# One low one-hot of every second group made by VectorE instead of ScalarE, in the count stage of a graph network kernel

## What was changed

For the groups with an even number, ScalarE makes only the first three of the four low one-hots. VectorE makes the fourth with one compare of 128 x 125 elements, for the group two ahead, after TensorE has finished the window that used the buffer and before it adds that window to the counts. A new semaphore, `last_lo_ready`, tells TensorE that this one-hot is there.

```diff
+                def made_by_act(s):
+                    return J - 1 if s % 2 == 0 else J
+
                 def distance(g, s):
                     act.wait_ge(lo_ready, v * NG + g + 2)
-                    for j in range(J):
+                    for j in range(made_by_act(s)):
                         last = act.activation(away[s % 3][:, j, :], iota_k[:, 0:LO], ACT.Abs, bias=los[:, j, bass.ds(g, 1)])
...
-                    act.activation(ohl[:, s % 2, :, 0:LO], away[s % 3], ACT.Relu, scale=-1.0, bias=1.0).then_inc(lo_ready, 1)
+                    n = made_by_act(s)
+                    act.activation(ohl[:, s % 2, 0:n, 0:LO], away[s % 3][:, 0:n, :], ACT.Relu, scale=-1.0, bias=1.0).then_inc(lo_ready, 1)
...
-                def window(g, s):
+                def window(g, s, number):
                     pe.wait_ge(lo_ready, v * NG + g + 5)
                     pe.wait_ge(key_ready, v * NG + g + 1)
+                    if s % 2 == 0:
+                        pe.wait_ge(last_lo_ready, v * (NG // 2) + number + 1)
                     pe.wait_ge(win_free, v * NG + g + 1)
...
-                def add_window(g, s, done, base):
+                def last_lo(g):
+                    dve.tensor_scalar(ohl[:, 0, J - 1, 0:LO], iota_k[:, 0:LO], los[:, J - 1, bass.ds(g, 1)], 0.0, ALU.add, ALU.is_equal).then_inc(last_lo_ready, 1)
+
+                def add_window(g, s, done, base, more):
                     dve.wait_ge(win_done, done + 4)
+                    if more and s % 2 == 0:
+                        last_lo(g + 2)
                     dve.wait_ge(win_free, done + 3)
                     a = adj[:, :, bass.ds(base, W)]
                     dve.tensor_tensor(a, a, ps[:, s, 0:KW].rearrange("p (n h) -> p h n", h=HI), ALU.add).then_inc(win_free, 1)

+                last_lo(0)
                 for g in range(AHEAD):
                     one_hots(g, g)
```

More of the change, by code:

```diff
@@ L211, in build @@
         EDGE = [SumSignals(sem, n) for n in ("deg", "hop1", "hop2")]
-        counts_moved, degrees_redone, features_scaled, first_part_made, roots_redone, lo_ready, away_ready, ones_column_set = (sem(n) for n in ("counts_moved", "degrees_redone", "features_scaled", "first_part_made", "roots_redone", "lo_ready", "away_ready", "ones_column_set"))
+        counts_moved, degrees_redone, features_scaled, first_part_made, roots_redone, lo_ready, away_ready, ones_column_set, last_lo_ready = (sem(n) for n in ("counts_moved", "degrees_redone", "features_scaled", "first_part_made", "roots_redone", "lo_ready", "away_ready", "ones_column_set", "last_lo_ready"))
         ident16_made, rel16_made, top_ready, top_moved, one_top_ready, scale_ready = (sem(n) for n in ("ident16_made", "rel16_made", "top_ready", "top_moved", "one_top_ready", "scale_ready"))
@@ L533, in _ @@
                     for s in range(4):
-                        window(i * 4 + s, s)
+                        window(i * 4 + s, s, i * 2 + s // 2)
                 for s in range(2):
-                    window(NQUAD * 4 + s, s)
+                    window(NQUAD * 4 + s, s, NQUAD * 2 + s // 2)
             def add_up_all(S):
@@ L696, in _ @@
             dve.wait_ge(xw_product, 7)
+            dve.wait_ge(ones_column_set, 1)
             dve.sem_inc(win_free, 4)
@@ L720, in _ @@
                             base = bases_of(g, 4)
-                        add_window(g, s % 4, v * NG + g + 1, base[s])
+                        add_window(g, s % 4, v * NG + g + 1, base[s], True)
                 for g in range(4 * STEADY, NG):
@@ L725, in _ @@
                         one_hots(g + AHEAD, (g + AHEAD) % 4)
-                    add_window(g, g % 4, v * NG + g + 1, base)
+                    add_window(g, g % 4, v * NG + g + 1, base, g + 2 < NG)
                 dve.tensor_scalar(keys, keys, -float(KW), None, ALU.add).then_inc(next_windows_set, 1)
```

## The program it belongs to

```python
edge_index = jnp.stack([src, dst])
# layer 0: two hops over the normalised adjacency, with self-loops
deg = segment_sum(ones, col, n)
norm = rsqrt(deg)[row] * rsqrt(deg)[col]
for _ in range(2):
    h = segment_sum(norm[:, None] * h[row], col, n)
x = layernorm(x + relu(h @ W.T + b))
# layer 1: a matrix for each relation, mean over incoming edges
rel_weight = einsum('rb,bio->rio', coeff, basis)
msg = x[src] @ rel_weight[edge_type]
out = segment_sum(msg, dst, n) / max(in_degree, 1)
return layernorm(x + out + x @ self_weight + bias)
```

## The kernel as it stood

| what | before |
|---|---|
| median of 3 runs | 1723.24 us (1722.79 to 1725.23) |
| profiled execution, its own time | 1717.37 us |
| its span in the profile | 1715.4 us |
| busy, VectorE / ScalarE / TensorE, 150 to 300 us | 138.56 / 150.00 / 83.47 us |
| granted TensorE clock, 150 to 300 us | 1.00 of full speed |

### Profiler output for the unedited kernel

How to read it: one execution, slowest core, us unless ns; L and a number is a source line. 1 busy time by engine, 2 the same in 40 slices (tenths; PEclk the granted TensorE clock), 3 DMA queues, 4 the chain that set the end, 5 groups by cost and what they waited for, 6 DMA issues and landing times.

```text
span 1715.4 us, 23974 instructions
## 1 busy us (share of the span) xinstructions
PE 1088.4 (63%) x5728; PEld 893.5 (52%) x5728; DVE 775.9 (45%) x1909; ACT 472.7 (28%) x1396; POOL 886.9 (52%) x829
## 2 busy tenths in 40 slices
PE   4555555554888566666666666666666666666663
PEld 1311111112866366666666666666666666666663
DVE  7799999996666422222222222222222222222223
ACT  1599999994057500000000000000000000000000
POOL 6100000000000077777777777777777777777773
PEclk9899999997999855555555555555555555555555
DMA  3000000002057611111111111111111111111111
GB/s 72 2 0 0 0 0 0 0 0 30 2 172 241 191 25 24 24 25 24 24 25 24 23 25 24 24 24 24 25 24 24 24 24 24 24 24 24 24 24 30
DMA packets 53185, 57.73 MB, mean 34 GB/s; under 512 B 27031, under 2 KB 27034, under 8 KB 53090
## 3 DMA queue, kind: packets, MB, share of 16 engines
q0 software_dynamic: 25856, 26.53, 8.2%
q1 hardware_dynamic: 23969, 29.48, 6.0%
q10 hardware_dynamic: 3327, 1.31, 0.4%
HBM read 30.17 MB, written 26.92 MB: 33 GB/s over the span
## 4 chain that ended last, share of the span: by engine, by line
POOL 34%; issue 27%; ACT 12%; PE 10%; DMA 8%; DVE 4%; ACTq 2%; SPq 1%; POOLq 1%; DVEq 0%
POOL adj L302 34%; PE ps L550 6%; ACT u L367 6%; DMA adj<-table,idx 4%; ACT away L367 3%; DMA table<-u 3%; PE ps L586 2%; ACT u L438 1%; SPq L260 1%; ACTq L367 1%; ACTq L365 1%; ACT u L373 1%; DVE adj L643 1%; PE ps L614 1%; DMA u<-adj 0%
## 5 line engine op out<-in xcount | busy, mean ns | idle before, releaser
L302 POOL DMA_INDIRECT adj<-table,idx x808 | 849.6, 1052 | 247.4 <-issue 234.9
L550 PE MATMUL ps<-adj 128*125 128x64 f32 x3232 | 728.3, 418 | 379.3 <-DMA adj<-table,idx 362.2
L550 PEld LDWEIGHTS ps<-adj 128*125 128x125 f32 x3232 | 693.8, 329 | 413.8 <-DMA adj<-table,idx 203.3
L775 DVE TENSOR_TENSOR adj<-adj,ps 125x128 f32 x202 | 58.3, 289 | 779.8 <-PE ps L550 779.8
L392 ACT CAST idx<-rows 128x4 int32 (+1 forms) x202 | 39.7, 197 | 1044.0 <-PE ps L550 1042.2
L529 PE MATMUL ps<-u 128*128 128x450 f16 x808 | 189.9, 357 | 149.8 <-ACT u L373 140.9
L323 POOL IOTA adj<- 128x250 f32 x1 | 0.3, 346 | 542.8 <-DMA table<-u 542.8
L767 DVE TENSOR_TENSOR adj<-adj,key 128x1000 f32<-128x1000 f32 x202 | 242.1, 1199 | 34.0 <-issue 32.0
L701 DVE TENSOR_SCALAR u<-iota_k,u 128x450 f16<-128x450 f16 x808 | 216.3, 332 | 7.2 <-PE ps L516 7.2
L529 PEld LDWEIGHTS ps<-u 128*128 128x128 f16 x808 | 66.0, 97 | 273.4 <-issue 203.7
L367 ACT ACTIVATE u<-iota_k,u 128x125 f16<-128x125 f16 x540 | 172.7, 413 | 0.9 <-ACTq L362 0.9
(11 more groups left out here) (146 smaller groups left out, 306.5 us busy)
## 6 DMA issues: line engine op xcount, KB each, us to landing
table<-u SPq DMA_DIRECT2D x100, 224.0 KB
adj<-table,idx POOLq DMA_INDIRECT x808, 2.4
table<-u SPq DMA_DIRECT2D x100, 26.0 KB
u<-rel_dram SPq DMA_DIRECT2D x2, 512.0 KB, 6.2
xs<-in_x ACTq DMA_DIRECT2D x1, 700.0 KB
rel_dram<-adj SPq DMA_DIRECT2D x1, 512.0 KB, 3.9
adj<-in_L_gnn_basis ACTq DMA_DIRECT2D x1, 480.0 KB, 7.4
out<-adj SPq DMA_DIRECT2D x1, 364.0 KB
```

What stands on the lines that cost most here:

```text
L302: pool.indirect_dma_start(got[:, s, j, :], None, rows_of, bass.IndirectOffsetOnAxis(ap=idx[:, s, j:j + 1], axis=0)).then_inc(S.got[s], 16)
L550: last = pe.matmul(ps[0:LO, 2 * o + h, 0:D], oh2[:, o, j, h * LO:(h + 1) * LO], got[:, s, j, :], start=(j == 0), stop=(j == J - 1))
L775: dve.tensor_tensor(a, a, ps[0:LO, 2 * s:2 * s + 2, 0:D], ALU.add).then_inc(S.free, 1)
```

## On the chip

Change in run time: +0.41%.

| kernel | median of its runs | ratio to before (95% interval) | count stage |
|---|---|---|---|
| before | 1724.4 us (8 runs) | | 340.1 us |
| changed | 1732.3 us (8 runs, 1728.21 to 1734.83) | 1.0041 (1.0027 to 1.0056) | 351.4 us |

The kernel became slower by 0.4%, about 7 to 8 us. The count stage is taken here from VectorE's first compare to the end of its last add: from 65.06 to 405.17 us in the trace before and from 65.47 to 416.83 us in the trace after, 11.3 us more. The spans of the two traces differ by more (1730.6 against 1715.4 us), but the profiled execution of before, with 1717.37 us, was 7 us faster than the median of its runs, and that of after, with 1732.46, was not.

What follows compares the result with a forecast made beforehand. The prediction took ScalarE and VectorE as equally paced in the count stage; 17 us of extra compares on VectorE, less what 4.8 us of waits hide, add about 15 us, giving 1738 us, range 1731 to 1745.

Steps and rivals of the forecast that it cites:

- The two engines have the same pace, each on its own account.: Count stage: ScalarE needs 6.65 us and VectorE 6.67 us for four groups, VectorE not held back by ScalarE.
- 0.17 us for each of 101 compares: 17 us.: VectorE in the count stage: each extra compare 125 wide costs 0.17 us, between 0.07 and 0.25; 17 us over 101.
- The strongest way to the other side: Count stage: extra compare runs inside 0.49 us of base loads; stage gains about 2%, kernel near 1716 us; faster: 0.06.
- Less what the 4.8 us of waits hide: about 15 us.: Count stage: VectorE's 4.8 us of waits for TensorE hide part of the 17 us, leaving about 15 us.
- All on the path.: End of the count stage: the whole loss of about 15 us lengthens the kernel, since VectorE's last add ends the stage.
- The new semaphore costs TensorE little.: TensorE in the count stage: little cost, as the compare for the second next group is made once its buffer is free.

## Review

### Why the prediction was right

The direction, the range and the cause held: 1738 us was forecast (1731 to 1745), 1732.3 measured. The size held less well: a loss of 15 us was forecast, and 7 to 8 us were measured, near the low end of the range. The main cause of the loss is the time of the extra compare on VectorE, an engine without room for it: its own sequence of compares, base loads (the loads of the window bases into registers) and adds needs 6.62 us for four groups, where most of the count stage ran at 6.67 us before, and 6.92 us with the compare. With that compare alone, into a tile that nobody reads, and ScalarE's work left whole, the kernel took 1734.24 us against 1723.3 us of the kernel before in 24 runs made beside it, and the stage 352.1 us against 340.1.

Point by point:

- **"The two engines have the same pace, each on its own account."** The forecast had both engines at 6.67 us for four groups, with VectorE not held back by ScalarE. That was right to 0.05 us, and not quite as stated. The profile before has ScalarE busy 150.00 of 150 us and the chain of waits running through it alone, while VectorE was busy 138.56 us. From about 148 us on ScalarE did set the pace: of VectorE's 0.49 us of idle time at the base loads, read as loads alone, 0.04 to 0.05 were a wait for ScalarE, as the 0.45 us earlier in the same stage show. With an eighth of ScalarE's one-hot work taken away and nothing given to VectorE, four groups fell from 6.67 to 6.62 us, the stage from 340.1 to 335.8 us and the kernel by 0.31% (0.16 to 0.45%), and no more. What told beforehand that VectorE had hardly any room was not its busy share but what ended its idle time: in the stage 4.8 us were put down to another engine, and 21.1 us to its own base loads. The Trainium skill, page "Perfetto Trace Analysis", section "Identifying the Most-Contended Engine", takes the engine of highest occupancy for the most contended one and says to optimize it first. By that rule ScalarE would have been relieved and the stage shortened; the measurement agrees to 4.3 us of 340 and no further, since the engine at 92% lay directly behind.
- **"0.17 us for each of 101 compares: 17 us."** The price was a little high. Between the kernel with ScalarE's relief alone and the changed kernel, which adds the compare and TensorE's wait for it, the stage grew from 335.8 to 351.4 us: 15.5 us, or 0.154 us for a compare. In a group without base loads it cost 0.16 us (1.68 us for a group, against 1.52). In a group with base loads it cost 0.14 (2.19 us from add to add, against 2.05 with the relief alone): the compare starts after 0.37 us of idle time where the add had started after 0.45, and the add follows it after 0.22 us. The strongest way to the other side that the forecast named, a compare that disappears in the idle time of the loads, is thus real, but it hid 0.08 us of 0.22, and only in every second compare. Against the kernel before, a group with base loads grew by only 0.09 us (2.20 against 2.11), because the wait for ScalarE went with the same change.
- **"Less what the 4.8 us of waits hide: about 15 us."** What came back was sized about right, but the sum was not carried through: 17 less 4.8 is 12.2, and 15 counts only some 2 us of the 4.8. ScalarE's relief alone shortened the stage by 4.3 us; 15.5 for the compares less 4.3 give, to rounding, the 11.3 us that the traces show. Part of it is seen directly at the end of the stage: the last four adds took 4.49 us before, from the start of the first to the end of the last (400.68 to 405.17), three of them with waits for TensorE of 1.99 us together, and 3.63 us after (413.20 to 416.83), with no such wait.
- **"All on the path."** The stage grew by 11.3 us in the traces, and the whole by 7 to 8 us in the timed runs (the interval of the ratio is 4.7 to 9.7 us). In the four other kernels the whole, against 1723.3 us of the kernel before, moved nearly as the stage did: with ScalarE's relief alone by -4.3 us (stage -4.3), with the compare alone by +10.9 (+12.0), with the base loads moved ahead of the compares in the kernel before by +5.2 (+6.1) and in the changed kernel by +22.9 (+22.0). The traces differ outside the stage too: from its end to the end of the span the six profiled kernels, which are the same there, took 1310.2 to 1319.6 us, the two of before and after 1310.2 and 1313.8. A trace of one execution fixes the stage, not the whole. That this scatter explains the difference of some 3 us is argued and not shown.
- **"The new semaphore costs TensorE little."** The new semaphore makes TensorE wait for VectorE's compare before every second window. The forecast was right in effect, for another reason than low waits: from 75 to 405 us TensorE waited 141.1 us for the compare, and hardly any of that reached VectorE, which waited 1.8 us for TensorE. With the compare made but not waited for, the stage was as long (352.1 us against 351.4).

On the compare's own size: compares of 450 columns take 0.25 us from start to start and 125 columns 0.16, so 325 columns are worth about 0.09 us and some 0.13 us remain in both. The Trainium skill, page "VectorE: DVE Perf Modes", section "The TRN2 errata", counts a fixed part plus the columns divided by 4 in the fastest mode, at 0.96 GHz; an estimate by it is 0.085 us for 325 columns, which the trace agrees with. Its fixed part of 58 cycles (0.06 us) is too small here; the section itself says that about 150 cycles were measured, for one wide copy, and this trace, from start to start, lies between the two.

### What to carry to other kernels

Before moving work from a full engine to one that looks 8% idle, ask what ends the idle time of the second: if it is nearly all the engine's own loads and not another engine, there is next to no room, and the move only changes which engine is last. An idle gap that the profile puts down to one cause can hold a little of another: compare it with the same gap in a stretch where that other cause is absent (here 0.49 us against 0.45). Two engines that feed each other can have the same pace; then the chain of waits names one of them, relieving it is worth the small distance to the other (here 0.05 us in 6.67), and any work put on the other is paid in full. A narrow instruction need not cost in proportion to its width: 125 of 450 columns, about a quarter, took here two thirds of the time.

### What was not expected of the hardware

Loading four window bases into registers leaves VectorE idle for a time that depends on the instruction ahead of the loads: 0.37 us behind four compares where the new compare comes next and 0.45 where the add does (0.49 with the wait for ScalarE), 0.64 to 0.65 us behind an add. Loading them ahead of the four compares and not behind them made both kernels slower, by 14 us in the changed one (1746.18 against 1732.3) and by 5 us in the kernel before (1728.49 against 1723.3).

TensorE's granted clock fell in part of the stage. The busy time of each engine in two stretches of the changed kernel (PE, PEld, DVE, ACT and POOL, each with its number of instructions, then the granted clock as a share of full speed, the DMA share and GB/s):

```profile
150.00:300.00 150.00, 73.54 (x345) 30.23 (x346) 141.84 (x478) 132.57 (x392) 0.00 (x0) 1.00 0.00 0
300.00:400.00 100.00, 63.38 (x232) 23.28 (x231) 94.85 (x320) 88.42 (x260) 0.00 (x0) 0.81 0.00 0
```

Before the change it was 1.00 in both. In the changed kernel it was below 1.00 earlier in the stage too (0.66 from 85 to 95 us). In the kernel before with its base loads moved, where TensorE waits for no such compare, the clock was 0.92 from 150 to 300 us and 0.88 from 300 to 400; the runs do not show what made it fall in either. At the lower level two windows took 3.2 us, as one of the longest pieces of the chain from 75 to 405 us shows (granted clock 0.50 from 303.15 to 306.34 us):

```profile
303.15 3.19 PE ps L535 x8
```

It did not lengthen the stage: VectorE needs about 3.46 us for two groups, and from 251.36 to 396.66 us its adds came 21 times four groups apart at 6.92 us, across both stretches.
